# Fewer groups in the opening, the causal mask on TensorE, ranks split into 128s and rest, and output weights loaded behind the gathers

## The edit

Four parts move together. The opening keeps q and k for tiles 0 to 3 only; the qk groups of tiles 4 to 7 go to periods 0 to 3, and the x rows of tiles 4 to 10 wait for weight loads. The causal mask of the picked tokens' attention is added by two more matmuls (identity times mask) to the scores in PSUM, no longer by VectorE. A rank is split into a multiple of 128 and a rest: four one-hot instructions of four tiles each compare the rest with 128 columns, and the 128s select into which of four column groups a tile's values go, so that each tile has one matmul of 20 columns instead of four of 5. The output weights of the second layer are loaded in four parts, behind the gathers of the second sequence's picks; these tiles are turned and projected two steps earlier. The x1 rows gathered for the residual are held back by the attention's steps.

```diff
-    r = [("qk", blk, 4 * j + i) for i in range(4)] if n >= 4 else []
+    r = [("qk", blk, 4 * j + i) for i in range(4)]
...
-    if 9 <= u < 13:
-        r += [("t", 27 + u, 0), ("t", 27 + u, 1)]
-    r += [SEL_QK[i] for i in range(16) if 13 + i * 18 // 16 == u]
+    if 7 <= u < 11:
+        r += [("t", 29 + u, 0), ("t", 29 + u, 1)]
+    r += [SEL_QK[i] for i in range(16) if 11 + i * 20 // 16 == u]
...
-START_QK = [("qk", 0, g) for g in range(4)]
-for _i in range(12):
-    START_QK += [("qk", 1, _i), ("qk", 0, 4 + _i)]
-START_QK += [("qk", 1, g) for g in range(12, 16)]
-START_GROUPS = START_QK + [("v", t, hf) for t in range(4) for hf in range(2)]
+START_QK = [("qk", 0, g) for g in range(16)]
+START_GROUPS = START_QK + [("v", t, hf) for hf in range(2) for t in range(4)]
...
+                if 4 <= m < 9:
+                    e.wait_ge(s_wqk[3 * m - 10], 16)
+                elif 9 <= m < 11:
+                    e.wait_ge(s_wv[1], 16)
                 if 8 <= m < 11:
-                    e.wait_ge(s_g, GI[("qk", 1, 8)] + 1)
...
-                if g < 6:
-                    e.wait_ge(s_x0[(1, 3, 4, 5, 6, 7)[g]], 16)
+                if g < 3:
+                    e.wait_ge(s_x0[g + 1], 16)
                 e.dma_start(out=wa.c(g * 1024, 1024), in_=aqk[g]
                             ).then_inc(s_wqk[g], 16)
             for hf in range(2):
                 e.dma_start(out=wa.c(16384 + hf * 4096, 4096), in_=av[hf]
                             ).then_inc(s_wv[hf], 16)
+            e.wait_ge(s_x0[7], 16)
+            e.wait_ge(s_xl[2], 16)
             e.dma_start(out=wo.c(0, 8192), in_=awo[:, :]).then_inc(s_wo, 16)
 
...
             default_row(30)
+            default_row(31)
+            rank_own(31)
             split_gain(30)
-            rank_own(31)
-            e.wait_ge(s_op, 64)
-            e.dma_start(out=wo.c(0, 8192), in_=fwo[:, :]).then_inc(s_fwo, 16)
-            default_row(31)
             split_gain(31)
             for m in range(36, 40):
                 gather_ln(m)
             for i in range(4):
+                e.wait_ge(s_pv, 2 * i + 1)
+                e.dma_start(out=wo.c(2048 * i, 2048), in_=fwo[:, 2048 * i:2048 * i + 2048]
+                            ).then_inc(s_fwo, 16)
+            for i in range(4):
 
                 if i == 0:
 
                     e.wait_ge(s_g, GI[("t", 39, 1)] + 1)
                     e.memset(v1.ap(64, (65, 64), (1, 1)), 1.0).then_inc(s_vones, 1)
+                e.wait_ge(s_pv, 7 + i)
                 gather(r1, i, i, s_yr[i])
 
             def load_w2(i):
...
-            def one_hot(b, c, buf):
-                k = 16 * b + c
-                if c == 0:
-                    e.wait_ge(s_rank, 15 * (b + 1))
-                if c >= 4:
-                    e.wait_ge(s_pkmm, k - 3)
-                e.tensor_scalar(buf, iota.c(0, 512), rank.c(k, 1), None, ALU.is_equal
+            def split_ranks(b):
+
+                e.wait_ge(s_rank, 15 * (b + 1))
+                asc.up(e.tensor_tensor(rgt.ap(0, (4, 16), (1, 4)),
+                                       rank.ap(16 * b, (1, 16), (0, 4)),
+                                       iota.ap(128, (0, 16), (1, 4)), ALU.is_gt))
+                e.wait_ge(s_as, asc.v)
+                asc.up(e.tensor_reduce(rhi.c(0, 16), rgt.ap(0, (4, 16), (1, 4)),
+                                       mybir.AxisListType.X, ALU.add))
+                e.wait_ge(s_as, asc.v)
+                asc.up(e.scalar_tensor_tensor(rlo.c(0, 16), rhi.c(0, 16), -128.0,
+                                              rank.c(16 * b, 16), ALU.mult, ALU.add))
+                asc.up(e.tensor_tensor(req.ap(0, (4, 16), (1, 4)),
+                                       rhi.ap(0, (1, 16), (0, 4)),
+                                       iota.ap(0, (0, 16), (1, 4)), ALU.is_equal))
+                e.wait_ge(s_as, asc.v)
+
+            def values(b):
+
+                e.wait_ge(s_gsp, 64 * (b + 1))
+                e.tensor_tensor(rval.ap(0, (20, 16), (5, 4), (1, 5)),
+                                idc.ap(80 * b, (5, 16), (0, 4), (1, 5)),
+                                req.ap(0, (4, 16), (1, 4), (0, 5)), ALU.mult
+                                ).then_inc(s_rv, 1)
+
+            def one_hot(q, buf, a):
+
+                e.tensor_tensor(buf.ap(a, (128, 4), (1, 128)),
+                                iota.ap(0, (0, 4), (1, 128)),
+                                rlo.ap(4 * q, (1, 4), (0, 128)), ALU.is_equal
                                 ).then_inc(s_oh, 1)
 
-            def add_picks(first, src, c0, v):
-                e.wait_ge(s_pkmm, v)
-                if first:
-                    pkc.up(e.tensor_copy(pk.c(0, 20), src[:, c0:c0 + 20]))
-                else:
-                    e.wait_ge(s_pk, pkc.v)
-                    pkc.up(e.tensor_tensor(pk.c(0, 20), pk.c(0, 20), src[:, c0:c0 + 20],
-                                           ALU.add))
+            def take_picks(b, src, c0):
+                e.wait_ge(s_pkmm, 16 * (b + 1))
+                pkc.up(e.tensor_copy(pk.c(0, 20), src[:, c0:c0 + 20]))
 
...
-            for m in range(1, 8):
+            for m in range(1, 4):
                 x_stats(m)
                 x_shift(m - 1)
                 if m >= 2:
                     keep_turned(m - 2)
-            x_shift(7)
-            phi(START_QK[0])
-            keep_turned(6)
-            phi(START_QK[1])
+            x_shift(3)
+            keep_turned(2)
+            keep_turned(3)
+            for i, key in enumerate(START_QK):
+                phi(key)
+                if i in (5, 8, 11, 14):
+                    x_stats(4 + (i - 5) // 3)
+                if i in (6, 9, 12, 15):
+                    x_shift(4 + (i - 6) // 3)
+                if i in (9, 12, 15):
+                    keep_turned(4 + (i - 9) // 3)
             keep_turned(7)
-            for key in START_QK[2:]:
-                phi(key)
             x_stats(8)
-            e.wait_ge(s_const, 96)
...
-                e.tensor_tensor(both[:, :, w - 128:w], both[:, :, w - 128:w],
-                                mask.ap(0, (0, 2), (1, 128)), ALU.add
-                                ).then_inc(s_mx, 1)
-                e.wait_ge(s_mx, u + 1)
                 e.tensor_reduce(nm.c(k, 2), both[:, :, 0:w], mybir.AxisListType.X,
                                 ALU.max, negate=True).then_inc(s_nm, 1)
...
-            def pick(b, c, buf, dst, c0):
-                k = 16 * b + c
-                e.wait_ge(s_oh, k + 1)
+            def pick(b, c, dst, c0):
+                e.wait_ge(s_oh, 4 * b + c // 4 + 1)
                 if c == 0:
-                    e.wait_ge(s_gsp, 64 * (b + 1))
-                for rc in range(4):
-                    ins = e.matmul(dst[:, c0 + 5 * rc:c0 + 5 * rc + 5],
-                                   buf.c(buf_at(b, c) + rc * 128, 128),
-                                   idc.c(5 * k, 5), start=False, stop=True,
-                                   skip_group_check=True)
-                ins.then_inc(s_pkmm, 1)
-
-            def buf_at(b, c):
+                    e.wait_ge(s_rv, b + 1)
                 if b == 0:
-                    return 512 + 512 * (c % 4) if c % 4 < 3 else 0
-                return 512 * (c % 4)
+                    buf, a = (gm, 512 + 128 * c) if c < 12 else (oh4, 128 * (c - 12))
+                else:
+                    buf, a = gm, 128 * c
+                e.matmul(dst[:, c0:c0 + 20], buf.c(a, 128), rval.c(20 * c, 20),
+                         start=False, stop=True, skip_group_check=True
+                         ).then_inc(s_pkmm, 1)
 
...
+                if u == 0:
+                    e.wait_ge(s_const, 80)
                 for i in range(2):
-                    ins = e.matmul(
+                    e.matmul(
                         score_bank[u % 2][i][:, 0:128 * (qt + 1)],
                         qk.c(qk_at(b, True, qt, pair), 128, p0=64 * i, n=64),
                         qk.ap(qk_at(b, False, 0, pair), (1024, qt + 1), (1, 128),
-                              p0=64 * i, n=64), start=True, stop=True)
+                              p0=64 * i, n=64), start=True, stop=False,
+                        skip_group_check=True)
+                for i in range(2):
+                    ins = e.matmul(
+                        score_bank[u % 2][i][:, 128 * qt:128 * (qt + 1)],
+                        identb.c(0, 128), mask.c(0, 128), start=False, stop=True,
+                        skip_group_check=True)
                 ins.then_inc(s_su, 1)
```

More of the change, by code:

```diff
@@ L191, in build_program @@
     c_idf = din("c_idf", [128, 128])
-    c_iota = din("c_iota", [128, 512])
+    c_iota = din("c_iota", [128, 132])
     c_idc = din("c_idc", [128, 160], BF16)
@@ L204, in build_program @@
         dense = xlnT.end
-        iota = Buf(arena, dense + 45056 + 45216 + 32768 + 4096, 512, F32)
+        iota = Buf(arena, dense + 45056 + 45216 + 32768 + 4096, 132, F32)
         tri = Buf(arena, iota.end, 384, BF16)
@@ L223, in build_program @@
```

(132 more changed lines are left out.)

## What the kernel has to compute

```python
# x: (16, 2048, 1024) f32, 16 heads of 64; bias-free weights
def linear_attention(x):                 # layer 1
    q, k, v = phi(x @ Wq.T), phi(x @ Wk.T), x @ Wv.T      # phi = elu + 1
    S, z = cumsum(outer(k, v)), cumsum(k)                 # along the tokens, each head
    return (q @ S) / maximum(sum(z * q), 1e-6) @ Wo.T
def sparse_ffn(x):                       # layer 2
    idx = top_k(x @ w_router, 512)                        # 512 of the 2048 tokens
    s = x[idx]
    a = causal_softmax_attention(rmsnorm(s, g1)) @ W_out.T    # mask over the 512 picked
    h = rmsnorm(s + a, g2)
    x[idx] = s + a + (silu(h @ W1.T) * (h @ W2.T)) @ W3.T     # hidden size 2730
    return x
x = x + layernorm(linear_attention(layernorm(x)))
x = x + layernorm(sparse_ffn(layernorm(x)))
```

## Where the time went without the edit

| What | Value |
|---|---|
| time, median of 3 runs | 1,121.57 us |
| profiled execution, its own time | 1,119.91 us |
| its span on the slowest core | 1,118.4 us |
| TensorE matmuls busy | 961.8 us, 86% |
| VectorE busy | 708.1 us, 63% |
| ScalarE busy | 572.0 us, 51% |
| GpSimd busy | 248.8 us, 22% |
| DMA in the first 60 us | 187 GB/s, engines 98% busy |
| mean granted TensorE clock | 0.952 |

### Its profile

The page is one execution under the profiler, slowest core; times in us unless marked ns, Lnnn a source line. Parts: engine busy times, 40 slices in busy tenths (PEclk is TensorE's granted clock), DMA queues, the critical chain, the costliest instruction groups (busy, mean ns, idle before and its releaser), DMA issues.

```text
span 1118.4 us, 22434 instructions; the slowest of 8 cores (1112.0 to 1118.4 us)
## 1 busy us (share of the span) xinstructions
PE 961.8 (86%) x6612; PEld 481.9 (43%) x6724; DVE 708.1 (63%) x1592; ACT 572.0 (51%) x1199; POOL 248.8 (22%) x597
## 2 busy tenths in 40 slices
PE   2998689999999999999989882788487799999993
PEld 1444345545545455454444441444233344444441
DVE  5434668888889899988877766565555210332443
ACT  4664447667666676675645434565555343332211
POOL 2000113323323233233444231100100030140101
PEclk9999789999999999999999995899799799999997
DMA  8992345445356454343557546566873269661011
GB/s 209 167 208 57 98 124 140 109 128 143 105 124 149 108 124 123 93 107 105 138 118 148 138 78 150 118 102 117 161 100 59 47 94 163 96 138 64 38 57 57
DMA packets 135206, 128.62 MB, mean 115 GB/s; under 512 B 106118, under 2 KB 106630, under 8 KB 134320
## 3 DMA queue, kind: packets, MB, share of 16 engines
q1 hardware_dynamic: 116688, 76.60, 28.0%
q0 software_dynamic: 17824, 50.33, 23.9%
q10 hardware_dynamic: 576, 0.24, 0.1%
HBM read 114.56 MB, written 20.97 MB: 121 GB/s over the span
## 4 chain that ended last, share of the span: by engine, by line
PE 67%; DVE 12%; issue 9%; ACT 7%; DMA 3%; DVEq 1%; POOL 0%; ACTq 0%; POOLq 0%; SPq 0%
PE pj L1474 18%; PE pj L1532 13%; PE pj L1482 9%; PE pOO L1562 8%; PE pj L1516 3%; PE pj L1805 3%; PE pXY L1549 2%; PE pOO L1805 2%; PE pXY L1805 2%; DMA arena<-arena 1%; DVE arena L1008 1%; ACT arena L1356 1%; PE pOO L1621 1%; DVE arena L710 1%; DVE arena L764 1%
## 5 line engine op out<-in xcount | busy, mean ns | idle before, releaser
L1474 PE MATMUL pj<-arena 128*128 128x512 bf16 x1236 | 288.0, 381 | 10.9 <-issue 3.2
L1474 PEld LDWEIGHTS pj<-arena 128*128 128x128 bf16 x1280 | 119.5, 98 | 145.0 <-issue 11.3
L1532 PE MATMUL pj<-arena 128*128 128x512 bf16 (+1 forms) x686 | 159.4, 388 | 12.6 <-ACT arena L1236 7.1
L1482 PE MATMUL pj<-arena 128*128 128x512 bf16 x630 | 152.8, 389 | 1.8 <-issue 0.9
L1562 PE MATMUL pOO<-arena 128*128 128x512 bf16 x484 | 116.1, 380 | 6.6 <-issue 3.2
L764 DVE TENSOR_TENSOR arena<-pXY,arena 128x512 bf16<-128x512 f32 x128 | 82.1, 684 | 53.0 <-PE pXY L1549 52.2
L1532 PEld LDWEIGHTS pj<-arena 128*128 128x128 bf16 (+1 forms) x704 | 68.1, 99 | 97.0 <-issue 22.0
L753 DVE SCALAR_TENSOR_TENSOR arena<-arena 128x512 bf16<-128x512 f32 x128 | 85.9, 687 | 32.7 <-ACT arena L1195 32.7
L1482 PEld LDWEIGHTS pj<-arena 128*128 128x128 bf16 x640 | 61.7, 100 | 70.7 <-issue 6.9
L1114 DVE TENSOR_TENSOR arena<-arena 128x512 bf16<-128x512 f32 (+1 forms) x44 | 30.4, 692 | 91.0 <-ACT arena L1243 89.0
L1194 ACT ACTIVATE arena<-pj 128x512 f32<-128x512 f32 x128 | 76.0, 594 | 19.6 <-PE pj L1474 17.9
(11 more groups left out here) (192 smaller groups left out, 1556.6 us busy)
## 6 DMA issues: line engine op xcount, KB each, us to landing
arena<-x_in SPq DMA_DIRECT2D x64, 512.0 KB, 4.2
out<-arena SPq DMA_DIRECT2D x32, 512.0 KB, 2.9
arena<-w POOLq DMA_DIRECT2D x23, 256.0 KB, 5.5
arena<-w POOLq DMA_DIRECT2D x10, 512.0 KB, 5.8
arena<-w POOLq DMA_DIRECT2D x5, 1024.0 KB, 22.8
arena<-aqk POOLq DMA_DIRECT2D x16, 256.0 KB, 10.3
arena<-fqk POOLq DMA_DIRECT2D x16, 256.0 KB, 7.2
arena<-av POOLq DMA_DIRECT2D x2, 1024.0 KB, 26.4
```

The source lines that it names most:

```text
L1474: r = e.matmul(dst[:, 0:512], wa.c(key[2] * 1024 + k * 128, 128), xlnT.c(base + k * 512, 512), start=(k == 0), stop=(k == 7))
L1482: r = e.matmul(dst[:, 0:512], xlnT.c(base + k * 512 + (key[1] % 4) * 128, 128), wa.c(16384 + key[2] * 4096 + k * 512, 512), start=(k == 0) ...
L1532: r = e.matmul(dst[0:m, 0:512], src.c(a + k * m, m), xlnT.c(b * 4096 + k * 512, 512), start=(k == 0), stop=(k == 7))
```

## Timing with the edit

New time over old: 0.9763, so faster.

The changed kernel takes 1,096.49 us (median of 4 runs), the kernel before 1,122.56 us beside it. The ratio is 0.9763, with a 95% interval of 0.9733 to 0.9793: 26 us faster. 1,088 us was forecast. In one of the four runs of each kernel some cores ran at a lower granted clock (1,186 and 1,229 us), and the ratio and its interval leave these two out.

The account below looks back on a forecast made before the run. TensorE, busy for 86% of the span, was taken to bound the kernel. Savings of 18 + 10 + 3 + 3 = 34 us, of 1,121.6, gave 1,088 us, with a range of 1,075 to 1,105 us.

Parts of the forecast that it names:

- Opening: From 24 us to period 0: 28 us of groups leave, less 3 us weight waits and 7 us in period 0; 18 us saved.
- Hand-over to the picked tokens: From 672 to 720 us: second sequence's gathers start about 10 us earlier, one-hot comparisons cost VectorE less; 10 us saved together.
- Periods 18 to 22: In periods 18 to 22, the same change as at the hand-over to the selected tokens was expected to save 3 us.
- Mask: In attention, 64 mask additions of 0.43 us leave VectorE while 128 matmuls join TensorE; 3 us saved.

## Afterwards

### Why the prediction was right in direction and 8 us too hopeful

The main cause of the measured outcome is the opening. With the opening of the change put alone into the kernel before, the kernel took 1,102.1 us, 20.7 us less; the whole change took 1,096.5 us, 26.1 us less.

- **Opening, forecast 18 us.** The step was that 16 of 40 projection groups leave a stretch where TensorE is full (28 us), that 3 us of waits for weights come in, and that the groups are absorbed by the idle time of periods 0 to 3 except for 7 us in period 0. It held, a little too low: 20.7 us. From period 0 to 3 a period took 16.7 us with four more groups in each, at a granted clock of 0.95 where it had been 0.80. The order of the loads was more than a risk: with the groups moved and the loads in their old order, the kernel took 1,109.8 us and TensorE waited up to 15 us for weights. With x rows held behind weights, it waited 1 us. A wait that the sum did not have came in: 4.4 us in the changed kernel, on its slowest core, for the DMA transpose of k that period 0 needs. The DMA engines are busy for 99% of the time from 24 to 80 us; which transfer held this one back is not shown.
- **Hand-over to the picked tokens, forecast 10 us.** This step failed. Its mechanism was seen correctly at its start: the gathers began 10 us earlier, 26.2 instead of 36.2 us after the last period's transposes. The one-hot rows took 2.6 us of VectorE instead of 7.3, as forecast, and the first two attention steps became 4.4 us shorter. What was left out is where the 2 MB of output weights went. They landed among the steps, whose probabilities are turned by DMA. On the slowest core a transpose took 10.9 us in the median (6.0 us in the kernel before, 2.8 us without that load), TensorE waited 19.5 us for them, and steps 2 to 16 took 50.7 us instead of 43.8. The net of the hand-over there was minus 2.5 us (4.4 less 6.9). In the median over the cores the first two steps gained 4.0 us and steps 2 to 16 lost 1.1 us (44.8 instead of 43.7), a net gain of 2.9 us. With the load left out steps 2 to 16 took 37 to 39 us on every core and the kernel 1,082.3 us. Only then do the forecast 10 us appear: 4.2 and 5.6 us in the median over the cores. With it back ahead of the gathers the kernel took 1,091.9 us, so the move itself was worth nothing. (These gathers then came late again, for row statistics that the change had put two steps earlier.)
- **Periods 18 to 22, forecast 3 us.** The term was too large: 2.4 us came in, but period 18, which now holds the splitting of the ranks and three of the four one-hot instructions, became 1.7 us longer, and TensorE waited 1.8 us for VectorE in it. Net 0.7 us.
- **Mask, forecast 3 us.** Steps 16 to 63 became 4.7 us shorter. With the mask back on VectorE they took 161.7 us in the median over the cores instead of 156.3, but the whole kernel took 1,098.0 us, only 1.5 us more, which is within the uncertainty of the runs. So 3 us are neither shown nor excluded.
- **The slowest core.** The sum was made for one core. In the profiled execution one core ended at 1,074.1 us and the slowest at 1,094.9 us. Of these 20.8 us, 12.5 stand in steps 2 to 16 and 5.3 in the opening. In two other executions the cores ended 12 and 9 us apart, and without the output weights 7 to 13 us. Why steps 2 to 16 take one core 37.4 us, as without the load, and another 50.7 us was not found.

On the slowest core the four terms brought 21.1, minus 2.5, 0.7 and 4.7 us, in all 24 us of the 34 that were forecast. The opening and the mask brought more than their terms, and so hid part of what the hand-over missed.

The Trainium skill, page "DMA: Bandwidth & Descriptors", section "Issuing engines are not separate DMA queues", says that transfers started by different engines run on the same 16 DMA engines and interleave. The trace agrees: the weights were issued by GpSimd and the transposes by SyncE, and without the former the latter landed in 2.8 us in the median instead of 10.9 us (each on the slowest core of its run).

### What to carry to other kernels

Work that stands in a full stretch and can be done in periods whose engine idles comes nearly free; read the length of a period with and without that work, and order the loads by first use before counting on it. When a load is moved away from one wait, look up what else uses DMA where it lands: here the gathers started 10 us earlier and the attention steps paid for it. Ahead of the gathers or behind them, the 2 MB took 10 to 14 us of this kernel; only without them was the time lower. With several cores, read every core of more than one execution before a spread is explained.

### What the runs showed that was not expected

- Beside four loads of 512 KB, paced one by one by the attention steps, the DMA transposes took 10.9 us in the median on one core and 5.8 us on another of the same execution. Without the loads they took 2.8 us on the slowest core.
- Four more projection groups in each of periods 0 to 3 left the length of a period at 16.7 us (16.9 before). The granted clock had been 0.80 there while TensorE was busy for 44 of 61 us, and rose to 0.95 with 57 of 59 us busy.
- Taking 0.43 us from VectorE in each attention step shortened steps 16 to 63 by 5.4 us in the median over the cores, although TensorE got two more matmuls a step, but moved the whole kernel by only 1.5 us.
